# First attention of a four-layer kernel: the column sums of the softmax are folded over the partition halves before one product adds them up

## The chip, the cores and the metric

The kernel runs on one core of one Trainium2 chip. The metric is device time in microseconds (us) of one execution. Three runs of the kernel before gave 839.54, 839.54 and 840.06 us, median 839.54.

## The reference, cut to what matters

Four layers, each an attention-like block and a feed-forward block; the change lies in the attention of layer 0, with 2 batches (b) of 512 tokens at width 256 (the projection works on 16 heads of 128). The product with the values sums over the queries alone, so that each value row is scaled by the column sum of the softmax:

```python
scores = jnp.einsum('bhqd,bhkd->bhqk', q, k) / jnp.sqrt(jnp.float32(D_HEAD))
probs = jax.nn.softmax(scores, axis=-1)
values = jnp.einsum('bhqk,bhkd->bhkd', probs, v)
```

## The kernel before

All engines run hand-written instruction streams that meet at semaphores. The first attention is a loop over 16 heads; TensorE, VectorE, ScalarE, GpSimd and SyncE each have their own function for a head, with an order written out by hand. An f32 matrix product is made of three passes (`product`, lines 99 to 104): each operand is split into a rounded high part and the rest, and high*high, high*low and low*high are added up in PSUM.

Per head there are eight score tiles n = 0..7 of 128 queries by 512 keys, four for each batch. A tile goes round a ring of engines: TensorE writes the scores to one of four PSUM banks (`score`, three passes); VectorE takes the row maximum (`row_max`, line 1522); ScalarE takes the exponential in place with its row sum (`exponent`, line 2153); VectorE inverts the row sum (`invert`, line 1527) and adds the scaled tile to the accumulator `acc[b]` (`accumulate`, lines 1534 and 1537). In VectorE's order `invert` and `accumulate` of tile n-1 stand around `row_max` of tile n. I call that a step: step n runs from one reciprocal (of tile n-1) to the next. Some steps carry one more VectorE operation: `rest_q` (line 1514) in steps 3 and 5, and `values` (line 1545) in steps 0 and 4. A bank may be written again once `accumulate` of the tile four before is done.

Between the scores TensorE projects the next head's q, k and v (six tiles of six passes), ScalarE copies them out of PSUM behind certain exponentials (`queries` behind 1 and 4, `keys` with two copies behind 2 and 5, `value_rows` behind 6 and 7), and GpSimd makes the low parts (`split_qkv`, two operations of 768 columns, and `rest_k`, two of 512).

When the four tiles of a batch are accumulated, `acc[b]` holds 128 query rows by 512 keys, and its sum over the partitions is wanted in all partitions. `split_sums` on GpSimd makes a high part (line 727) and a low part (line 729), and `colsum` on TensorE multiplies both by a matrix of ones (lines 966 and 967) into bank 7; VectorE's `values` then multiplies by v. `colsum(h-1, 1)` comes after score 3 of head h, `colsum(h, 0)` at its end. The last head has no projection; its own sums are taken with `whole=True`, as one f32 product of the unsplit accumulator (line 963). Bank 7 is single, so each `colsum` waits for the `values` before it (`vals_done`). Behind the last head TensorE goes on to the output projection: `out_rows`, first two heads as whole f32 products, then heads in three passes whose low parts GpSimd makes (lines 762 to 770).

SyncE's loop (lines 527 to 531) loads the next-but-one head's weights, 384 KB, when the projection of the head between is done.

Of the kernel before, what the change touches and what calls it, by code (L numbers as in the profile page):

```python
# [24 lines left out]
P = 128  # L25
# [94 lines left out]
def build(nc, a, out, layers=4):  # L120
    ctx = ExitStack()
    with ctx:
# [34 lines left out]
        mhalf = sb("mhalf", [P, 256])  # L157
# [20 lines left out]
        acc_hi = [part(arenaD, 5632 + S * b, S) for b in range(B)]  # L178
        prob = [bank[3 + q][:, :] for q in range(4)]
# [214 lines left out]
        con_in, ident_in, wo_in, zeros_dve = sem("con_in"), sem("ident_in"), sem("wo_in"), sem("zeros_dve")  # L394
# [12 lines left out]
        HALVES, ONES, ZEROS = 1, 2, 3  # L407
        ln_var, ln_rstd, xn_done = sem("ln_var"), sem("ln_rstd"), sem("xn_done")
# [13 lines left out]
        acc_rounded, acc_split, consts_rounded = sem("acc_rounded"), sem("acc_split"), sem("consts_rounded")  # L422
        colsum_ready, vals_done = sem("colsum_ready"), sem("vals_done")
# [19 lines left out]
        gold_done = sem("gold_done")  # L443
# [49 lines left out]
        def _(sp):  # L493
# [14 lines left out]
            sp.wait_ge(zeros_dve, 1)  # L508
# [18 lines left out]
            with sp.Fori(1, NH // 2) as pair:  # L527
                for q in range(2):
                    sp.wait_ge(proj_ready, 12 * pair + 6 * q - 6)
                    sp.dma_start(wqkv[q], a["wqkv"][bass.ds(2 * pair + q, 1)].rearrange("h p (c w) -> (h p) c w", c=DC)  # L530
                                 ).then_inc(wqkv_in[q], 16)
# [112 lines left out]
        def _(pool):  # L644
# [79 lines left out]
            def split_sums(h, b):  # L724

                pool.wait_ge(acc_done, ACC0 + 8 * h + 4 * b + 4)
                pool.tensor_tensor(r(acc_hi[b]), acc[b], ones[:, 0:1].to_broadcast([P, S]), ALU.mult).then_inc(acc_rounded, 1)  # L727
# [31 lines left out]
            split_sums(NH - 2, 1)  # L759
# [13 lines left out]
            pool.wait_ge(slots_zero, 16)  # L773
# [49 lines left out]
            if layers > 2:  # L823
                pool.wait_ge(w2_in, 16)
                v, hi = part(arenaC, 0, DC * (768 + E2)), part(arenaC, 10752, DC * (768 + E2))
                pool.wait_ge(wq_rounded, 1)
                pool.tensor_tensor(r(v), v, rounded(hi), ALU.subtract).then_inc(wq_split, 1)
                rsqrt(2)
                pool.wait_ge(gold_done, 1)
# [50 lines left out]
        def _(pe):  # L880
# [77 lines left out]
            def colsum(h, b, whole=False):  # L958
# [7 lines left out]
                pe.matmul(bank[7][:, :], ones_r[:, :].bitcast(F32R), r(acc_hi[b]), start=True, stop=False)  # L966
                pe.matmul(bank[7][:, :], ones_r[:, :].bitcast(F32R), r(acc[b]), start=False, stop=True).then_inc(colsum_ready, 1)  # L967

            def head(h, q, first=False, last=False):

                for n in range(8):
                    score(h, q, n)
                    if n == 3 + last and not first:
                        colsum(h - 1, 1)
# [8 lines left out]
                    if n == 7:  # L983
                        if last:
                            logits_turn()
                        colsum(h, 0, whole=last)
# [448 lines left out]
        def _(dve):  # L1435
# [62 lines left out]
            dve.memset(arenaB[:, NE * SLOTS // P * D // 2:NE * SLOTS // P * D], 0.0).then_inc(zeros_dve, 1)  # L1498
# [48 lines left out]
            def head(h, q, first=False, last=False):  # L1547
                for n in range(8):
# [20 lines left out]
            dve.wait_ge(slots_zero, 16)  # L1569
# [335 lines left out]
            if layers > 2:  # L1905
# [47 lines left out]
                def following(e, q, between=None, ahead=None):  # L1953

                    for n in range(4):
                        mult(e + 1, 1 - q, n)
                        if isinstance(e, int) and e == 0:
                            golden_part(1, n)
                            if n == 3:
                                dve.sem_inc(gold_done, 1)  # L1960
# [163 lines left out]
        def _(act):  # L2124
# [24 lines left out]

            def exponent(h, n):  # L2150
# [444 lines left out]
```

## Time and profile before

| | |
|---|---|
| median of three runs | 839.54 us |
| span of the profiled execution | 837.9 us |
| TensorE busy (matmul / weight load) | 826.0 / 709.6 us |
| VectorE, ScalarE, GpSimd busy | 624.9, 478.4, 471.2 us |
| step 0 of head 1 to step 0 of head 15 | 35.76 to 238.98 us |
| granted TensorE clock, mean | 1.000 |

The profiled execution has a span of 837.9 us, 1.6 us under the median, which also holds what lies outside the first and last instruction. All times below are from the span's start. A busy TensorE is not TensorE at its peak, since matmuls overlap in the pipeline: what one product costs is read from start to start.

### The profile page before, as it was taken

To read this page: it belongs to the slowest core of one execution; us is meant where nothing else is said; L and a number is where in the kernel's file an instruction comes from. 1 tells how busy PE (TensorE), PEld (TensorE's weight loads), DVE (VectorE), ACT (ScalarE), POOL (GpSimd) and SP (SyncE) were. 2 spreads that over 40 slices of the span, in tenths; PEclk is the share of its full clock that TensorE was granted. 3 is DMA by queue.
4 is the path that set the end of the run, shared out by engine and by line. 5 is a ranking of instruction groups with operands and counts; after the bars stand their busy time and mean duration, and the time that the engine had idled before them with its cause. 6 is when DMAs were issued, how large, how long until landed. Compare 5 with 4: busy or idle time off the path is not lost.

```text
span 837.9 us, 15615 instructions
## 1 busy us (share of the span) xinstructions
PE 826.0 (99%) x5436; PEld 709.6 (85%) x5436; DVE 624.9 (75%) x1267; ACT 478.4 (57%) x953; POOL 471.2 (56%) x327
## 2 busy tenths in 40 slices
PE   8999999999999999999999999999999999999998
PEld 7888888888867899999999888888889988876688
DVE  6899999999997665665567788687676785436767
ACT  3666666666674565655553475743453435367743
POOL 6676767677684855575757021019948316718820
PEclk9999999999999999999999999999999999999999
DMA  8101010000005385556313150011111010030001
GB/s 340 43 20 38 19 38 19 28 28 19 19 1 188 146 283 184 184 166 193 110 32 94 59 201 14 1 52 51 38 38 38 14 63 1 1 151 4 2 2 51
DMA packets 23345, 62.19 MB, mean 74 GB/s; under 512 B 3137, under 2 KB 13633, under 8 KB 20225
## 3 DMA queue, kind: packets, MB, share of 16 engines
q1 hardware_dynamic: 21760, 57.35, 19.8%
q0 software_dynamic: 1536, 4.20, 1.6%
q8 instruction: 30, 0.49, 0.2%
q14 instruction: 19, 0.15, 0.1%
HBM read 50.00 MB, written 8.39 MB: 70 GB/s over the span
## 4 chain that ended last, share of the span: by engine, by line
PE 88%; DVE 6%; POOL 2%; ACT 2%; issue 1%; DMA 1%; SPq 0%; DVEq 0%; POOLq 0%
PE banks L102 26%; PE banks L104 26%; PE banks L103 26%; PE banks L1387 3%; POOL arenaC L875 1%; PE banks L1373 1%; PE banks L1023 1%; PE banks L967 1%; PE banks L966 1%; DVE x L1457 1%; DVE arenaB L1892 1%; PE banks L888 1%; PE banks L1010 1%; PE banks L1056 1%; DMA arenaC<-in_wqkv 1%
## 5 line engine op out<-in xcount | busy, mean ns | idle before, releaser
L2153 ACT ACTIVATE banks<-banks,small 128x512 f32<-128x512 f32 x128 | 84.9, 664 | 70.8 <-DVE small L1522 70.8
L1522 DVE TENSOR_REDUCE small<-banks 128x1 f32<-128x512 f32 x128 | 86.7, 677 | 4.4 <-PE banks L104 4.4
L104 PE MATMUL banks<-arenaC_rounded,arenaD_rounded 128*128 128x512 f32 (+1 forms) x256 | 89.4, 349 | 0.0
L102 PE MATMUL banks<-xnT_rounded,arenaD_rounded 128*128 128x512 f32 x224 | 87.8, 392 | 1.1 <-POOL arenaC_rounded L741 0.9
L103 PE MATMUL banks<-s_tok_rounded,arenaD_rounded 128*128 128x512 f32 x224 | 87.2, 389 | 0.0
L104 PE MATMUL banks<-xnT_rounded,arenaD_rounded 128*128 128x512 f32 x192 | 74.8, 390 | 0.0
L104 PE MATMUL banks<-xnT_rounded,arenaC_rounded 128*128 128x512 f32 x192 | 74.7, 389 | 0.0
L102 PE MATMUL banks<-arenaC_rounded 128*128 128x512 f32 (+1 forms) x192 | 70.9, 369 | 1.2 <-DVE arenaC L1537 0.6
L1537 DVE SCALAR_TENSOR_TENSOR arenaC<-banks,small,arenaC 128x512 f32<-128x512 f32 x96 | 71.2, 741 | 0.0
L103 PE MATMUL banks<-arenaD_rounded,arenaC_rounded 128*128 128x512 f32 (+1 forms) x192 | 67.9, 354 | 0.0
L727 POOL TENSOR_TENSOR arenaD_rounded<-arenaC,ones 128x512 fp32r<-128x512 f32 x30 | 31.3, 1042 | 47.4 <-DVE arenaC L1537 46.5
L102 PE MATMUL banks<-arenaB_rounded,arenaC_rounded 128*128 128x256 f32 (+2 forms) x172 | 55.4, 322 | 0.0
L104 PEld LDWEIGHTS banks<-arenaC_rounded,arenaD_rounded 128*128 128x128 f32 x256 | 48.0, 188 | 5.0
L657 POOL TENSOR_TENSOR rstd<-veps,mhalf 128x2 f32<-128x2 f32 x16 | 12.2, 762 | 69.1 <-DVE veps L1468 69.1
L788 POOL TENSOR_TENSOR arenaD_rounded<-arenaD,arenaB_rounded 128x1024 fp32r<-128x1024 f32 (+1 forms) x12 | 37.6, 3147 | 23.7 <-ACT arenaB_rounded L2217 23.7
L102 PEld LDWEIGHTS banks<-xnT_rounded,arenaD_rounded 128*128 128x128 f32 x224 | 42.0, 188 | 10.0 <-POOL arenaC_rounded L741 1.0
L102 PE MATMUL banks<-xnT_rounded,arenaB_rounded 128*128 128x512 f32 x128 | 50.3, 393 | 0.0
L103 PEld LDWEIGHTS banks<-s_tok_rounded,arenaD_rounded 128*128 128x128 f32 x224 | 42.1, 188 | 8.5
L103 PE MATMUL banks<-arenaC_rounded,arenaB_rounded 128*128 128x320 f32 (+2 forms) x144 | 49.1, 341 | 0.0
L722 POOL TENSOR_TENSOR arenaD_rounded<-arenaD,arenaC_rounded 128x512 fp32r<-128x512 f32 x32 | 41.5, 1297 | 12.6 <-ACT arenaD L2144 12.6
L104 PE MATMUL banks<-arenaB_rounded,arenaC_rounded 128*128 128x256 f32 (+1 forms) x140 | 46.1, 329 | 0.0
L103 PE MATMUL banks<-arenaB_rounded,arenaC_rounded 128*128 128x320 f32 (+2 forms) x140 | 45.8, 327 | 0.0
(445 smaller groups left out, 2689.3 us busy)
## 6 DMA issues: line engine op xcount, KB each, us to landing
arenaD<-in_wexp SPq DMA_DIRECT2D x8, 1060.0 KB, 5.8
arenaD<-in_wexp SPq DMA_DIRECT2D x8, 1024.0 KB
arenaC<-in_wqkv SPq DMA_DIRECT2D x16, 384.0 KB, 3.0
arenaD<-in_wexp SPq DMA_DIRECT2D x8, 512.0 KB, 3.6
slots<-arenaB SPq DMA_DIRECT2D x1, 2560.0 KB, 9.9
arenaB<-in_sw SPq DMA_DIRECT2D x1, 2084.0 KB, 7.5
arenaC<-in_wo SPq DMA_DIRECT2D x1, 2048.0 KB, 15.3
arenaC<-slots SPq DMA_DIRECT2D x8, 256.0 KB, 3.2
```

The lines of the kernel that those rows point to most:

```text
L102: pe.matmul(o, r(lhs[0]), r(rhs[0]), start=start, stop=False)
L103: pe.matmul(o, r(lhs[0]), r(rhs[1]), start=False, stop=False)
L104: return pe.matmul(o, r(lhs[1]), r(rhs[0]), start=False, stop=stop)
L657: pool.tensor_tensor(rstd[:, sl], veps[:, sl], mhalf[:, sl], ALU.pow).then_inc(ln_rstd, 1)
L722: pool.tensor_tensor(r(klo[q][:, sl]), klo[q][:, sl], rounded(kT[q][:, sl]), ALU.subtract).then_inc(klo_done, 1)
L727: pool.tensor_tensor(r(acc_hi[b]), acc[b], ones[:, 0:1].to_broadcast([P, S]), ALU.mult).then_inc(acc_rounded, 1)
L788: pool.tensor_tensor(r(v), v, rounded(h), ALU.subtract).then_inc(w_split, 1)
L875: pool.tensor_tensor(d, d, con[:, C_CAUSAL:C_CAUSAL + P].unsqueeze(1).unsqueeze(1).to_broadcast([P, 2, 2, P]), ALU.mult).then_inc(causal_d ...
L1387: mm = pe.matmul(bank[6 + m % 2][32 * hh:32 * hh + 32, 256 * which + q0 - 256 * h:256 * which + 256], lhs, prob3[u % 4][:, hh, at:at + w], ...
L1522: dve.tensor_reduce(negmax[:, n % 4:n % 4 + 1], bank[3 + n % 4][:, :], AX.X, ALU.max, negate=True).then_inc(max_done, 1)
L1537: ins = dve.scalar_tensor_tensor(acc[n // ST], prob[n % 4], inv, acc[n // ST], ALU.mult, ALU.add)
L2153: act.activation(prob[r], prob[r], ACT.Exp, bias=negmax[:, r:r + 1], accum_out=rowsum[:, r:r + 1]).then_inc(exp_done, 1)
```

## The change

For heads 0 to 14, the sum over partitions is begun outside TensorE:

- SyncE gets two more transfers for each accumulator (`swap_sums`): the lower 64 partitions of `acc[b]` go to the upper half of a buffer `turned_over[b]`, and the upper to the lower half, 128 KB each. They are queued around the weight loads (`load_next`), which keep their condition.
- GpSimd adds `acc[b]` to that buffer (`fold_sums`), so that both halves hold the sum of the two halves. ScalarE rounds it to the high part (`round_sums`), and GpSimd writes the low part over the high part in the lower 64 partitions alone (`rest_sums`). `split_sums` goes.
- `colsum` is one product with ones: partitions 0 to 63 give the low parts, 64 to 127 the high parts.
- `colsum(h-1, 0)` and `colsum(h-1, 1)` come after scores 2 and 6 of head h, the last head too, and `values` in steps 2 and 6 there.
- `round_sums(h-1, 1)` stands behind exponential 3, `round_sums(h, 0)` behind exponential 7 and its `value_rows`.
- VectorE's `accumulate` waits for the fold (first tile of a batch) and, for the last tile, also for the low part of the sum before in that buffer.
- Two semaphores are merged into others, and GpSimd's constant `mhalf` shrinks from 256 to 8 columns to make room.

```diff
+            def swap_sums(h, b):
+                sp.wait_ge(acc_done, ACC0 + 8 * h + 4 * b + 4)
+                for half in range(2):
+                    sp.dma_start(turned_over[b][64 * half:64 * half + 64], acc[b][64 - 64 * half:P - 64 * half]).then_inc(acc_swapped, 16)
+            with sp.Fori(0, NH // 2 - 2) as pair:
                 for q in range(2):
+                    swap_sums(2 * pair + q + 1, 0)
+                    load_next(2 * pair + q + 4, q)
+                    swap_sums(2 * pair + q + 1, 1)
...
+            def fold_sums(h, b):
+                pool.wait_ge(acc_swapped, 64 * h + 32 * b + 32)
+                pool.tensor_tensor(turned_over[b], turned_over[b], acc[b], ALU.add).then_inc(acc_folded, 1)
+            def rest_sums(h, b):
                 pool.wait_ge(acc_rounded, 2 * h + b + 1)
-                pool.tensor_tensor(r(acc[b]), acc[b], rounded(acc_hi[b]), ALU.subtract).then_inc(acc_split, 1)
+                pool.tensor_tensor(r(acc_hi[b][0:64]), turned_over[b][0:64], rounded(acc_hi[b][0:64]), ALU.subtract).then_inc(acc_split, 1)
             def head(h, q, turn, first=False):
                 if not first:
-                    split_sums(h - 1, 1)
-                split_qkv(h + 2, q, turn)
+                    rest_sums(h - 1, 0)
+                if turn is not None:
+                    split_qkv(h + 2, q, turn)
+                if not first:
+                    fold_sums(h - 1, 1)
                 rest_k(h + 1, 1 - q, 0)
-                split_sums(h, 0)
+                if not first:
+                    rest_sums(h - 1, 1)
                 rest_k(h + 1, 1 - q, 1)
+                fold_sums(h, 0)
...
-            split_sums(NH - 3, 1)
-            rest_k(NH - 1, 1, 0)
-            split_sums(NH - 2, 0)
-            rest_k(NH - 1, 1, 1)
+            head(NH - 2, 0, None)
+            rest_sums(NH - 2, 0)
             for b in range(B):
                 sl = slice(b * S, (b + 1) * S)
                 link(pool.tensor_tensor(r(head_hi(LATE)[0][:, sl]), vals[:, LATE, sl], ones[:, 0:1].to_broadcast([P, S]), ALU.mult))
-            split_sums(NH - 2, 1)
+                if b == 0:
+                    fold_sums(NH - 2, 1)
+            rest_sums(NH - 2, 1)
...
                 pe.wait_ge(acc_split, 2 * h + b + 1)
-                pe.matmul(bank[7][:, :], ones_r[:, :].bitcast(F32R), r(acc_hi[b]), start=True, stop=False)
-                pe.matmul(bank[7][:, :], ones_r[:, :].bitcast(F32R), r(acc[b]), start=False, stop=True).then_inc(colsum_ready, 1)
+                pe.matmul(bank[7][:, :], ones_r[:, :].bitcast(F32R), r(acc_hi[b]), start=True, stop=True).then_inc(colsum_ready, 1)
...
-                    if n == 3 + last and not first:
-                        colsum(h - 1, 1)
+                    if n in (2, 6) and not first:
+                        colsum(h - 1, n // 4)
...
+                if n % ST == 0 and (not isinstance(h, int) or h):
+                    dve.wait_ge(acc_folded, 2 * h + n // ST - 1)
+                if n % ST == ST - 1:
+                    if not isinstance(h, int) or 0 < 2 * h + n // ST < 2 * NH - 1:
+                        dve.wait_ge(acc_folded, 2 * h + n // ST)
+                    if not isinstance(h, int) or 0 < h:
+                        dve.wait_ge(acc_split, 2 * h + n // ST - 1)
...
-                    if n == 0 and not first:
-                        values(h - 1, 1 - q, 0)
-                    if n == 4 and not first:
-                        values(h - 1, 1 - q, 1)
+                    if n in (2, 6) and not first:
+                        values(h - 1, 1 - q, n // 4)
...
+            def round_sums(h, b):
+                act.wait_ge(acc_folded, 2 * h + b + 1)
+                act.copy(r(acc_hi[b]), turned_over[b]).then_inc(acc_rounded, 1)
...
+                    if n == 3 and not first:
+                        round_sums(h - 1, 1)
...
+                    if n == 7:
+                        round_sums(h, 0)
```

## Rows read from the trace of the kernel before

**Rows 1.** The page, part 1: busy us (share of the span) xinstructions.

```profile
PE 826.0 (99%) x5436; PEld 709.6 (85%) x5436; DVE 624.9 (75%) x1267; ACT 478.4 (57%) x953; POOL 471.2 (56%) x327
```

**Rows 2.** Windows: one head, and the stretch behind the last head.

```profile
core 0: us, PE busy (x) PEld busy (x) DVE busy (x) ACT busy (x) POOL busy (x), PEclk, DMA share, GB/s
93.10:107.60 14.50, 14.50 (x66) 12.01 (x65) 13.47 (x29) 10.00 (x24) 10.50 (x8) 1.00 0.09 27
249.00:298.00 49.00, 49.00 (x206) 37.20 (x205) 36.17 (x77) 26.50 (x48) 31.09 (x24) 1.00 0.44 158
```

**Rows 3.** Timeline of TensorE: start, us, operation; the same product one head later.

```profile
107.53 0.39 PE L966 MATMUL banks<-arenaD_rounded,ones_r 128*128 128x512 f32 x1
...
107.98 0.39 PE L102 MATMUL banks<-arenaC_rounded 128*128 128x512 f32 x1
...
122.04 0.39 PE L966 MATMUL banks<-arenaD_rounded,ones_r 128*128 128x512 f32 x1
```

**Rows 4.** Timeline of VectorE: head 1 begins; steps 0 to 4 of a head; next head.

```profile
35.76 0.16 DVE L1527 RECIPROCAL small<-small 128x1 f32<-128x1 f32 x1 [0.19 <-ACT banks L2153]
...
108.42 0.16 DVE L1527 RECIPROCAL small<-small 128x1 f32<-128x1 f32 x1 [0.18 <-ACT banks L2153]
108.86 0.69 DVE L1522 TENSOR_REDUCE small<-banks 128x1 f32<-128x512 f32 x1 [0.29 <-PE banks L104]
...
110.73 0.15 DVE L1527 RECIPROCAL small<-small 128x1 f32<-128x1 f32 x1
...
112.32 0.16 DVE L1527 RECIPROCAL small<-small 128x1 f32<-128x1 f32 x1 [0.19 <-ACT banks L2153]
...
113.95 0.16 DVE L1527 RECIPROCAL small<-small 128x1 f32<-128x1 f32 x1 [0.19 <-ACT banks L2153]
...
115.91 0.15 DVE L1527 RECIPROCAL small<-small 128x1 f32<-128x1 f32 x1
...
117.83 0.15 DVE L1527 RECIPROCAL small<-small 128x1 f32<-128x1 f32 x1
...
122.92 0.16 DVE L1527 RECIPROCAL small<-small 128x1 f32<-128x1 f32 x1 [0.19 <-ACT banks L2153]
```

**Rows 5.** Timeline of ScalarE: exponential and value copy; two exponentials with two copies between.

```profile
107.60 0.66 ACT L2153 ACTIVATE banks<-banks,small 128x512 f32<-128x512 f32 x1 [0.34 <-DVE small L1522]
108.28 0.58 ACT L2148 COPY arenaC<-banks 128x512 f32<-128x512 f32 x1
...
113.14 0.66 ACT L2153 ACTIVATE banks<-banks,small 128x512 f32<-128x512 f32 x1 [0.37 <-DVE small L1522]
...
114.77 0.67 ACT L2153 ACTIVATE banks<-banks,small 128x512 f32<-128x512 f32 x1
```

**Rows 6.** Groups of GpSimd by line, 34 to 236 us: count, busy us, mean ns, idle before.

```profile
L722 POOL TENSOR_TENSOR arenaD_rounded<-arenaD,arenaC_rounded 128x512 fp32r<-128x512 f32 x28 | 36.3, 1296 | 10.5 <-ACT arenaD L2144 10.5
...
L716 POOL TENSOR_TENSOR arenaC_rounded<-arenaC,arenaD_rounded 128x768 fp32r<-128x768 f32 x13 | 24.1, 1852 | 1.0
L713 POOL TENSOR_TENSOR arenaD_rounded<-arenaC,ones 128x768 fp32r<-128x768 f32 x13 | 19.1, 1469 | 0.0
```

**Rows 7.** Transfers by line: count, KB each, median us from issue to landing.

```profile
arenaC<-in_wqkv SPq DMA_DIRECT2D x16, 384.0 KB, 3.0
...
arenaB_rounded<-arenaB_rounded SPq DMA_DIRECT2D x2, 256.0 KB, 3.5
...
arenaB_rounded<-arenaD_rounded SPq DMA_DIRECT2D x2, 128.0 KB, 2.0
```

**Rows 8.** Timeline of the last head, all engines.

```profile
238.98 0.16 DVE L1527 RECIPROCAL small<-small 128x1 f32<-128x1 f32 x1 [0.18 <-ACT banks L2153]
...
239.31 0.63 ACT L2191 CAST arenaD_rounded<-arenaC 128x512 fp32r<-128x512 f32 x1
...
243.27 1.30 POOL L762 TENSOR_TENSOR arenaC_rounded<-arenaC,arenaD_rounded 128x512 fp32r<-128x512 f32 x1
...
247.40 0.68 DVE L1545 TENSOR_TENSOR arenaB<-banks,arenaC 128x512 f32<-128x512 f32 x1
...
249.02 1.12 PE L963 MATMUL banks<-arenaC,ones 128*128 128x512 f32 x2
```

More of the change, by code:

```diff
@@ L156, in build @@
         rstd = sb("rstd", [P, NT])
-        mhalf = sb("mhalf", [P, 256])
+        mhalf = sb("mhalf", [P, NT])
+        folds = sb("folds", [P, S])
         ident = con[:, C_ID:C_ID + P]
@@ L178, in build @@
         acc_hi = [part(arenaD, 5632 + S * b, S) for b in range(B)]
+        turned_over = [g_tok[:, :, :].rearrange("p t d -> p (t d)")[:, 1280:1280 + S], folds[:, :]]
         prob = [bank[3 + q][:, :] for q in range(4)]
@@ L393, in build @@
         x_in = [sem(f"x_in{i}") for i in range(NT // 2)]
[L394 removed]
+        con_in, ident_in, wo_in = sem("con_in"), sem("ident_in"), sem("wo_in")
         wqkv_in = [sem(f"wqkv_in{q}") for q in range(2)]
@@ L407, in build @@
         HALVES, ONES, ZEROS = 1, 2, 3
+        ZEROED = 1
         ln_var, ln_rstd, xn_done = sem("ln_var"), sem("ln_rstd"), sem("xn_done")
@@ L422, in build @@
         acc_rounded, acc_split, consts_rounded = sem("acc_rounded"), sem("acc_split"), sem("consts_rounded")
+        acc_swapped, acc_folded = sem("acc_swapped"), sem("acc_folded")
         colsum_ready, vals_done = sem("colsum_ready"), sem("vals_done")
@@ L442, in build @@
         wdown_in = [sem(f"wdown_in{q}") for q in range(2)]
-        gold_done = sem("gold_done")
+        GOLDEN = 2
         had_ready, had_copied, had_done = sem("had_ready"), sem("had_copied"), sem("had_done")
@@ L507, in _ @@
             sp.dma_start(lam_in[:, :, :], a["lam"].to_broadcast([P, 128]).rearrange("p (i n) -> p i n", i=4)).then_inc(vec_in, 16)
-            sp.wait_ge(zeros_dve, 1)
+            sp.wait_ge(slots_zero, ZEROED)
             sp.wait_ge(filled, ZEROS)
@@ L525, in load_bias, with load_next @@
                 sp.dma_start(b2[q], a["b2"][e].to_broadcast([P, D])).then_inc(w2exp0_in[q], 16)
-            with sp.Fori(1, NH // 2) as pair:
-                for q in range(2):
-                    sp.wait_ge(proj_ready, 12 * pair + 6 * q - 6)
-                    sp.dma_start(wqkv[q], a["wqkv"][bass.ds(2 * pair + q, 1)].rearrange("h p (c w) -> (h p) c w", c=DC)
-                                 ).then_inc(wqkv_in[q], 16)
+            def load_next(h, q):
+                sp.wait_ge(proj_ready, 6 * h - 6)
+                src = a["wqkv"][h] if isinstance(h, int) else a["wqkv"][bass.ds(h, 1)].rearrange("h p w -> (h p) w")
+                sp.dma_start(wqkv[q], src.rearrange("p (c w) -> p c w", c=DC)).then_inc(wqkv_in[q], 16)
+            def swap_sums(h, b):
+                sp.wait_ge(acc_done, ACC0 + 8 * h + 4 * b + 4)
+                for half in range(2):
+                    sp.dma_start(turned_over[b][64 * half:64 * half + 64], acc[b][64 - 64 * half:P - 64 * half]).then_inc(acc_swapped, 16)
+            load_next(2, 0)
+            swap_sums(0, 0)
+            load_next(3, 1)
+            swap_sums(0, 1)
+            with sp.Fori(0, NH // 2 - 2) as pair:
+                for q in range(2):
+                    swap_sums(2 * pair + q + 1, 0)
+                    load_next(2 * pair + q + 4, q)
+                    swap_sums(2 * pair + q + 1, 1)
+            for h in (NH - 3, NH - 2):
+                swap_sums(h, 0)
+                swap_sums(h, 1)
             def load_slots(e, q):
@@ L772, in _ @@
             pool.wait_ge(routed, GET_AT)
-            pool.wait_ge(slots_zero, 16)
+            pool.wait_ge(slots_zero, ZEROED + 16)
             for t in range(NT):
@@ L828, in _ @@
                 rsqrt(2)
-                pool.wait_ge(gold_done, 1)
+                pool.wait_ge(dist_done, GOLDEN)
                 rotary_scores()
@@ L982, in head @@
                         logits_rows(n // 5)
[L983 to L986, printed above, removed]
+                    if n == 7 and last:
+                        logits_turn()
+                        colsum(h, 0, whole=True)
             pe.wait_ge(wqkv_split, 1)
@@ L1496, in between @@
                             turned_rest(layer + 1, i - 2)
-            dve.memset(arenaB[:, NE * SLOTS // P * D // 2:NE * SLOTS // P * D], 0.0).then_inc(zeros_dve, 1)
+            dve.memset(arenaB[:, NE * SLOTS // P * D // 2:NE * SLOTS // P * D], 0.0).then_inc(slots_zero, ZEROED)
             for b in range(B):
@@ L1568, in _ @@
             dve.tensor_tensor(r(gate_lo), gate, rounded(gate_hi), ALU.subtract).then_inc(gate_split, 1)
-            dve.wait_ge(slots_zero, 16)
+            dve.wait_ge(slots_zero, ZEROED + 16)
             head(0, 0, first=True)
@@ L1959, in following @@
                             if n == 3:
-                                dve.sem_inc(gold_done, 1)
+                                dve.sem_inc(dist_done, 1)
                         elif n == 1:
```

3 lines of the change are left out of this document (removed).

## The prediction, made before the changed kernel was run

> **What bounds the kernel now.** I read the page's busy times first, then windows over one head and over the stretch behind the last, then the timelines of the engines inside a head, and last the timeline of head 15, where the loop hands over to the output projection. The page shows TensorE busy for 99% of the span and VectorE for 75% [rows 1]; in one head TensorE is busy for all of 14.50 us, VectorE for 13.47, ScalarE for 10.00, GpSimd for 10.50 [rows 2]. So TensorE sets the pace, but VectorE is close behind, and how close is the whole question.
>
> TensorE: from one column-sum product to the same one a head later are 14.51 us [rows 3]. A head has 24 score, 36 projection and 4 column-sum passes, 64, hence 0.2266 us each; two passes in a row take 0.45 [rows 3], which agrees.
>
> The ring of VectorE and ScalarE: a head takes 14.50 us, from 108.42 to 122.92, and in it VectorE waits for TensorE once, 0.29 us before the maximum of step 0 [rows 4]. Without that wait the ring needs 14.21; if the maximum would also have begun under the tail of the 0.16 us reciprocal, some 14.15. The same comes from the steps: plain ones take 1.59 and 1.63 (their reciprocal waits for ScalarE), those with one more operation 1.96 and 1.92 [rows 4]; four of each, at 1.61 and 1.94, make 14.20. The ring is therefore a second bound, only 0.3 us under the first.
>
> **The change part by part.** *Passes.* Two passes leave each head: 62 x 0.2266 = 14.05 us, 0.45 less. Since the ring needs 14.20, TensorE alone no longer decides, and the head falls to the ring's 14.20, 0.30 less.
>
> *Does the new order change the ring?* `values` moves from steps 0 and 4 to 2 and 6: still four steps with one more operation. ScalarE gets two roundings. An exponential begins 0.82 after its step does and the next copy 0.68 after that [rows 4, 5]; an exponential and two copies take 1.63 until the next exponential [rows 5], so a copy needs about 0.48. Behind exponential 7 now stand the value copy and a rounding: 1.63, as long as a plain step leaves (1.61). I cost it at nothing, and at 0.1 a head if a rounding out of SBUF takes the 0.63 that such a copy lasts [rows 8].
>
> *Are the sums in time?* Times from the start of step 0 of head h, steps at 1.6, 3.2, 5.2, 7.1, 8.7, 10.7, 12.6. GpSimd: the rounding of sum (h-1, 0) begins behind the value copy at -0.14 + 0.48 = 0.34 and is done by 0.97; the low part, at 1.30 for 512 columns of two operands, ends at 2.3, `split_qkv` (1.47 + 1.85) at 5.6, the fold of (h-1, 1) at 6.9 [rows 5, 6]. Before it lie the transfers: the accumulator is complete within step 0, by 1.6; a swap of 2 x 128 KB lands after 2.0 (one of 128 KB) to 3.5 (256 KB) [rows 7], so by 5.1, under the splitting. The weight load that SyncE issues ahead of them (3.0 to landing) has its condition as before, and nothing else is queued on SyncE. ScalarE wants to round (h-1, 1) at 5.2 + 0.82 + 0.68 = 6.7, gets the fold at 6.95 and is done with its slot at 7.45, ahead of exponential 4 at 7.9: hidden, with some 0.45 to spare. That wait stands in front of the exponential, and so of the ring: if the cover is gone, each tenth costs 1.4 us over 14 heads. VectorE wants the same fold at 7.8, in step 4. The low part of (h-1, 1) ends at 9.5, behind `rest_k`; TensorE, free to run up to three tiles ahead, has its product after score 6, and `values` in step 6 wants it near 12. The fold of (h, 0) follows the second `rest_k` and ends near 13.9; VectorE asks for it about 14.9. All of GpSimd's work is 6 x 1.30 + 3.32 = 11.1 us of 14.2.
>
> GpSimd pays 1.30 for two operands [rows 6] where VectorE takes 0.68 for `values` at the same size, which reads two operands also [rows 8]. The Trainium skill (GPSIMD Engine Reference, section Engine selection) says to put elementwise work on VectorE, as GpSimd is about twice as slow with two inputs; the trace agrees, 1.9 times. By that rule the two folds would cost the ring 1.4 us a head, while on GpSimd they are covered; so I do not follow it here.
>
> *Sum over the loop.* Step 0 of head 1 is at 35.76 and step 0 of head 15 at 238.98, 203.2 us for 14 heads [rows 4, 8]; 14 x 14.20 = 198.8: 4.4 us earlier. (14.15 would give 5.1; 14.30, with ScalarE's 0.1, 3.0.) Head 0 gives nothing before its step 0 of head 1: without `values` the ring sets it.
>
> *The last head.* There TensorE has no projection and the ring sets the pace, and here the change costs. Before, from step 0 at 238.98: `values` of (14, 1) in step 4 at +8.42, the whole product of head 15 (line 963) at +10.04 [rows 8]. That product needs bank 7, so it waits for those `values`, which now stand in step 6. Three copies stand behind exponential 7 of head 14 (values, the new rounding, the 0.63 copy of line 2191, at +0.33 before [rows 8]): exponential 0 begins at about 0.82 + 0.55 = 1.37, step 1 at 2.16, step 6 at 2.16 + 4 x 1.61 + 1.94 = 10.54, and `values` ends 1.94 later, at 12.5. Line 963 moves from +10.04 to about +12.5: 2.5 us lost. From there TensorE is busy for 49.00 of 49.00 us [rows 2], so the loss is carried on in full; nothing ahead of it can be given back.
>
> GpSimd's low parts for the output (from line 762 on, at +4.29 before [rows 8]) wait behind the low part of (14, 1), which ends near 9.1: seven of them at 1.30 end at 18.2, and TensorE asks for the seventh after ten f32 products (about 0.45 each, from the two of line 963 in 1.12 with their tail) and six passes, 12.5 + 5.9 = 18.4. Just covered; 0 to 0.5. The last head thus costs 2.0 to 3.3.
>
> *The rest* (merged semaphores, a smaller memset, TensorE's product at the end of head 0): nothing on the path.
>
> Sum against the execution's own time: 837.9 - 4.4 + 2.5 = 836.0. It lies 1.64 under the median of 839.54, so the time is 839.54 - 1.9 = 837.6.
>
> **The rivals.** *TensorE alone bounds.* If the ring has slack that a step hides, all 0.45 a head are gained: 14 x 14.05 = 196.7, 6.5 earlier, less 2.5: 835.5. The Trainium skill (Perfetto Trace Analysis, section Identifying the Most-Contended Engine) takes the engine of highest occupancy as the one to optimise first, which would be TensorE here, at 99% [rows 1], and leads to this case. Against it: VectorE waited for TensorE for 0.29 a head and no more [rows 4].
>
> *The gain is eaten in the loop.* ScalarE's added copies and the new waits cost 0.1 to 0.2 a head: 837.6 + 1.4 to 2.8, so 839.0 to 840.4. For it: margins of 0 behind exponential 7 and 0.45 behind exponential 3. Against it: VectorE's reciprocal waits for ScalarE only in plain steps [rows 4].
>
> *Slower: the fold of (h-1, 1) holds ScalarE in front of exponential 4.* It decides from a fold that ends later than 7.4 instead of 6.9; each tenth beyond costs 14 x 0.1. Reached if the swap lands after 6.1, 4.5 us behind the accumulation, or if GpSimd's four operations up to there take 0.15 each more. At 0.3 beyond: 837.6 + 4.2 = 841.8. For it: two 128 KB transfers just behind a 384 KB load on one queue, and a trace that shows no such meeting. Against it: 3.5 as the longest for 256 KB [rows 7].
>
> *The last head's loss is smaller.* If TensorE reaches line 963 with only 1 us lost: 836.1.
>
> **How the numbers follow.** Forecast case 0.45 (836.6 to 838.6), TensorE alone 0.08, eaten 0.25, slower 0.16, smaller loss 0.06. A measurement of this kernel tells about 0.2%, 1.7 us, from no change: 837.9 and 841.2 are the bounds. Of the forecast case two thirds lie under 837.9: 0.30 + 0.08 + 0.06 = 0.44 faster; 0.15 of it and most of the eaten case, 0.22, are the same: 0.37; the slower case and the end of the eaten one: 0.19. The range of 8 in 10 runs from 835.4 to 841.2; the forecast's own is 836.6 to 838.6.
>
> **What would show it.** Right: a head of 14.15 to 14.25 us on VectorE, no wait for TensorE at step 0, TensorE with waits inside the head, line 963 about 12.5 after step 0 of head 15. Wrong: 14.05 with TensorE never idle (first rival); exponential 4 or 0 late behind a rounding (second and third); line 963 near +10 (fourth). I would be wrong altogether if transfers of half the partitions took much longer than the rows of whole ones, or if the waits added on VectorE cost time themselves.

## The result, and the profile after

The changed kernel took 843.1 us (median of 5 runs, 841.41 to 843.5) against 839.94 for the kernel before (5 runs): ratio 1.0037, 95% interval 1.0025 to 1.0049. It is slower, by 3.2 us, where 1.9 us less was forecast; the time lies above the range. The profiled execution spans 841.1 us, 3.2 more than before.

Part 1 of the page of the changed kernel, busy us (share of the span) xinstructions:

```profile
PE 825.0 (98%) x5406; PEld 703.8 (84%) x5406; DVE 626.5 (74%) x1267; ACT 497.1 (59%) x983; POOL 476.0 (57%) x327
```

Against [rows 1], thirty products are gone and thirty ScalarE copies have come (953 to 983 instructions), as the diff says. TensorE is still "busy" for 98%, so this part does not tell where the time went. The last head does. Timeline of VectorE and TensorE of the changed kernel there:

```profile
237.81 0.16 DVE L1556 RECIPROCAL small<-small 128x1 f32<-128x1 f32 x1 [0.19 <-ACT banks L2191]
...
240.25 0.47 PE L997 MATMUL banks<-arenaD_rounded,ones_r 128*128 128x512 f32 x1 [1.13 <-POOL arenaD_rounded L755]
...
247.13 0.47 PE L997 MATMUL banks<-arenaD_rounded,ones_r 128*128 128x512 f32 x1 [1.19 <-POOL arenaD_rounded L755]
...
250.42 2.08 PE L994 MATMUL banks<-arenaC,ones 128*128 128x512 f32 x2 [1.53 <-DVE arenaB L1581]
252.29 4.35 PE L1052 MATMUL banks<-arenaB,arenaC 128*128 128x512 f32 x8
256.08 0.79 PE L102 MATMUL banks<-arenaD_rounded 128*128 128x512 f32 x1
```

Two of these places in the timeline of TensorE of the kernel before (the others are in [rows 8]):

```profile
249.98 3.60 PE L1023 MATMUL banks<-arenaB,arenaC 128*128 128x512 f32 x8
253.01 0.80 PE L102 MATMUL banks<-arenaD_rounded 128*128 128x512 f32 x1
```

Three differences make the whole 3.1 us by which the output projection's first three-pass product is late (253.01 to 256.08):

| | before | after | forecast | measured |
|---|---|---|---|---|
| step 0 of head 15 | 238.98 | 237.81 | -4.4 | -1.2 |
| from there to the whole product (line 963, now 994) | 10.04 | 12.61 | +2.5 | +2.6 |
| from there to the first three-pass product | 3.99 | 5.66 | 0 | +1.7 |

The first line is the failure: a head took (237.81 - 35.42) / 14 = 14.46 us, where 14.52 was the time before and 14.20 the forecast. The last line is a slower TensorE, as the granted clock (the figure behind POOL's) shows in the windows of the changed kernel:

```profile
238.00:250.00 12.00, 8.49 (x38) 4.80 (x37) 10.41 (x22) 10.02 (x24) 8.82 (x8) 1.00 0.09 22
250.00:256.00 6.00, 5.58 (x9) 2.47 (x10) 5.67 (x11) 0.78 (x2) 6.00 (x6) 0.72 0.01 3
256.00:262.00 6.00, 6.00 (x21) 3.75 (x20) 4.53 (x22) 0.47 (x2) 0.89 (x2) 1.00 0.00 0
```

Before, the clock was 1.00 throughout this stretch, and line 963's pair took 1.12 us [rows 8] where line 994's takes 2.08.

**What closes the head.** The timelines of all engines of the changed kernel, from one weight load on SyncE to the next, read as one loop:

```profile
107.33 0.34 SPq L535 DMA_DIRECT2D arenaC<-in_wqkv  x1
107.43 0.16 DVE L1556 RECIPROCAL small<-small 128x1 f32<-128x1 f32 x1 [0.18 <-ACT banks L2191]
...
107.87 0.69 DVE L1551 TENSOR_REDUCE small<-banks 128x1 f32<-128x512 f32 x1 [0.28 <-PE banks L104]
...
110.32 1.47 POOL L736 TENSOR_TENSOR arenaD_rounded<-arenaC,ones 128x768 fp32r<-128x768 f32 x1 [0.55 <-DMA arenaC<-in_wqkv]
...
111.86 1.85 POOL L739 TENSOR_TENSOR arenaC_rounded<-arenaC,arenaD_rounded 128x768 fp32r<-128x768 f32 x1
...
113.67 1.29 POOL L750 TENSOR_TENSOR folds<-folds,arenaC 128x512 f32<-128x512 f32 x1
...
114.93 1.29 POOL L745 TENSOR_TENSOR arenaD_rounded<-arenaD,arenaC_rounded 128x512 fp32r<-128x512 f32 x1
114.99 0.67 DVE L1551 TENSOR_REDUCE small<-banks 128x1 f32<-128x512 f32 x1
115.00 0.62 ACT L2186 CAST arenaD_rounded<-folds 128x512 fp32r<-128x512 f32 x1 [0.44 <-POOL folds L750]
...
115.69 0.66 ACT L2191 ACTIVATE banks<-banks,small 128x512 f32<-128x512 f32 x1
...
116.19 1.28 POOL L755 TENSOR_TENSOR arenaD_rounded<-folds,arenaD_rounded 64x512 fp32r<-64x512 f32 x1
...
117.62 0.47 PE L997 MATMUL banks<-arenaD_rounded,ones_r 128*128 128x512 f32 x1
...
121.10 0.39 PE L104 MATMUL banks<-xnT_rounded,arenaC_rounded 128*128 128x512 f32 x1
...
121.67 0.34 SPq L535 DMA_DIRECT2D arenaC<-in_wqkv  x1
```

SyncE may load the weights once TensorE has ended tile 5 of the projection. The load takes 2.99 us to GpSimd's first operation on it, and GpSimd waits 0.55 for it. The split takes 3.35, fold, `rest_k` and low part 3.95 up to TensorE's column sum (line 997). Behind that stand tile 4, score 7 and tile 5: 4.05 us to the next load. Together 14.34, the distance of the two loads. Over the twelve loads from 34.85 to 194.21 us the distance to the next load is 14.29 to 14.61: the parts for the split (3.35 to 3.37), for fold to column sum (3.92 to 3.96) and for TensorE (4.05 to 4.10) hardly move, the load's own part goes from 2.91 to 3.23, and the distance goes with it. All links belonged to the kernel before except one: there GpSimd's `split_sums(h-1, 1)` stood ahead of the split of the weights. The change puts the fold and the low part behind it, and the column sum from score 3 to score 6, ahead of tiles 4 and 5. So the loop is shut.

VectorE feels it in step 0 of each head. The scores of tile 0 stand behind tile 5 on TensorE, and the row maximum (line 1551) waits for them: it begins 0.24 to 0.48 us behind the reciprocal in heads 2 to 14, and step 0 takes 1.94 on average. With the column sum moved, in the run e6 below, it is 0.11 to 0.12 and 1.67, and the other seven steps of the two kernels agree to about 0.02 each.

In the view of waits of the changed kernel, 36 to 236 us (engine, line, what it waited for: us in total, times, longest), its joints are among the waits that occur 13 times:

```profile
POOL arenaD_rounded L736 <- DMA arenaC<-in_wqkv: 8.0, 13, 0.8
ACT arenaD_rounded L2186 <- POOL folds L750: 7.4, 13, 0.7
...
PEld banks L997 <- issue: 7.1, 13, 0.7
```

No single one is long, 0.6 us a head, since each is a part of the same lag. The number of times alone is no sign of the loop: ScalarE's value copy waits for VectorE's `values` 13 times too, 7.1 us in all, and does so still, 7.7 us, in e6. Only the first head, from step 0 of head 1 to step 0 of head 2, took 14.19: the loop had not gone round yet. The other thirteen took 14.32 to 14.59.

### The profile page after: what moved, and what is told of

Read it like the earlier page. It is cut to its first block, busy times and chain, and to the rows that moved or that the text cites. A ratio compares the mean times of both kernels' runs of the same rounds, so it can differ in the third digit from the quotient of the medians.

```text
span 841.1 us, 15749 instructions
## 1 busy us (share of the span) xinstructions
PE 825.0 (98%) x5406; PEld 703.8 (84%) x5406; DVE 626.5 (74%) x1267; ACT 497.1 (59%) x983; POOL 476.0 (57%) x327
## 4 chain that ended last, share of the span: by engine, by line
PE 64%; POOL 13%; issue 11%; DVE 8%; ACT 3%; DMA 1%; POOLq 0%; SPq 0%; DVEq 0%; ACTq 0%
PE banks L102 18%; PE banks L104 18%; PE banks L103 18%; POOL arenaD_rounded L755 4%; PE banks L1416 3%; POOL arenaD_rounded L736 2%; POOL g_tok L750 2%; POOL folds L750 2%; POOL arenaC L906 1%; POOL arenaD_rounded L745 1%; DVE small L1551 1%; ACT banks L2191 1%; PE banks L1402 1%; DVE x L1486 1%; PE banks L1052 1%
## 5 line engine op out<-in xcount | busy, mean ns | idle before, releaser
L819 POOL TENSOR_TENSOR arenaD_rounded<-arenaD,arenaC_rounded 128x1024 fp32r<-128x1024 f32 (+1 forms) x11 | 32.9, 3011 | 23.5 <-ACT arenaC_rounded L2259 23.5
```

The source lines that it names most:

```text
L819: pool.tensor_tensor(r(v), v, rounded(h), ALU.subtract).then_inc(w_split, 1)
```

## The experiments

"Head" is (step 0 of head 15 - step 0 of head 1) / 14 in the profiled execution; "whole product" is the start of the last head's line 994 (by its number in each kernel) behind step 0 of head 15. Lines of each profile are those of its own kernel.

| run | us (runs) | ratio to before, 95% | head | whole product |
|---|---|---|---|---|
| the change | 843.1 (5) | 1.0037 [1.0025, 1.0049] | 14.456 | 12.61 |
| e1 split last | 841.19 (10) | 1.0013 [1.0004, 1.0023] | 14.245 | 12.62 |
| e2 whole (14, 1) | 839.32 (10) | 0.9994 [0.9984, 1.0003] | 14.476 | 10.52 |
| e3 both | 836.59 (5) | 0.9963 [0.9949, 0.9977] | 14.244 | 10.50 |
| e4 busy, 18 products | 842.51 (6) | 1.0032 [1.0019, 1.0045] | 14.445 | 13.71 |
| e4b busy, 8 products | 840.79 (10) | 1.0015 [1.0005, 1.0024] | 14.412 | 12.61 |
| e5 rounding later | 853.98 (2) | 1.0173 [1.0152, 1.0193] | 15.186 | |
| e6 column sum later | 839.74 (10) | 1.0004 [0.9995, 1.0014] | 14.199 | 12.62 |
| e7 e3, e6 and copy later | 835.84 (4) | 0.9957 [0.9941, 0.9974] | 14.241 | 10.10 |
| e8 as e7, split first | 835.6 (4) | 0.9951 [0.9935, 0.9968] | 14.201 | 10.10 |
| e9 fewer passes | 840.55 (8) | 1.0004 [0.9994, 1.0015] | 14.197 | |
| e10 load late | 920.1 (1) | | 19.826 | |
| e11 load late, e1 and e6 | 840.47 (1) | | 14.236 | |

### Cutting and shortening the loop: e1 and e6

e1 lets GpSimd split the weights behind the low part, so that the sums no longer wait for the load:

```diff
             def head(h, q, turn, first=False):
                 if not first:
                     rest_sums(h - 1, 0)
-                if turn is not None:
-                    split_qkv(h + 2, q, turn)
                 if not first:
                     fold_sums(h - 1, 1)
                 rest_k(h + 1, 1 - q, 0)
                 if not first:
                     rest_sums(h - 1, 1)
+                if turn is not None:
+                    split_qkv(h + 2, q, turn)
                 rest_k(h + 1, 1 - q, 1)
```

> The changed kernel with one edit: in GpSimd's order for a head, split_qkv stands behind rest_sums(h-1, 1) instead of ahead of fold_sums(h-1, 1). Theory (a closed chain sets the head: weight load issued when TensorE ends the head's projection, 3.0 to landing, split_qkv 3.35, fold, rest_k and low part 1.27 each, column-sum product, then 3.6 us of TensorE work to the end of the projection, 14.4 in all): the chain is opened, a head falls from 14.46 to the 14.2 of the ring, step 0 of head 15 comes 3.6 us earlier and the time is near 839.5. Rival 1 (ScalarE's roundings stand in front of exponentials): nothing changes, 843. Rival 2 (the added waits and transfers themselves cost the ring time): nothing changes, 843.

The head fell to 14.245. The time fell by 1.9 us and not by the 3.6 expected: the head stays 0.05 above the ring, 0.6 us in all, and the trace of e1 comes to step 0 of head 1 at 36.04 where that of the changed kernel has 35.42 (the traces of the table lie between 35.28 and 36.05 there). e6 leaves GpSimd as it is and takes tile 4 out of the loop's other end, by putting the column sum behind it. The loop then has six passes less, 14.34 - 1.36 = 13.0 us, which is under the ring:

```diff
-                    if n in (2, 6) and not first:
+                    if n in ((2, 6) if last else (2,)) and not first:
                         colsum(h - 1, n // 4)
...
                         project_tile(h + 1, 1 - q, tile)
+                    if n == 6 and not first and not last:
+                        colsum(h - 1, 1)
```

> The changed kernel with one edit: in the heads before the last, TensorE's column-sum product (h-1, 1) stands behind projection tile 4 instead of ahead of it. GpSimd's and ScalarE's orders are as in the changed kernel, fold and rounding come as late as there. Theory 1 (closed chain): the tile's 1.36 us leave the chain, 14.4 falls under the ring's 14.2, a head takes 14.2 and the time falls by 3 us to 840.1, like the run that moved split_qkv. Theory 2 (fold holds exponential 4): a head stays at 14.46, 843.

14.199, the forecast's 14.20. Timeline of VectorE of e6, a step 0:

```profile
120.71 0.17 DVE L1558 RECIPROCAL small<-small 128x1 f32<-128x1 f32 x1 [0.19 <-ACT banks L2193]
120.83 0.69 DVE L1553 TENSOR_REDUCE small<-banks 128x1 f32<-128x512 f32 x1
...
122.39 0.16 DVE L1558 RECIPROCAL small<-small 128x1 f32<-128x1 f32 x1 [0.21 <-ACT banks L2193]
```

In its waits over the same stretch GpSimd's wait for the load is down from 8.0 us to 0.9 (4 times, 0.3 at most), and ScalarE's for the fold is halved and costs nothing:

```profile
ACT arenaD_rounded L2188 <- POOL folds L750: 3.6, 11, 0.5
PEld banks L997 <- issue: 3.4, 13, 0.3
```

Two edits at two joints, with nothing in common but the loop, give nearly the same. e1 stays 0.05 above e6, in step 0 (1.72 against 1.67). There GpSimd's first fold of the head waits for the swap, 2 us in each of 14 heads, and the split stands behind it, so the second fold comes late: in the head that begins at 121.49 it ends at 121.83, and the rounding ahead of exponential 0 begins at 121.87, 0.51 behind the value copy, in e6 0.46.

### Lengthening it: e5 and e10

e5 puts `round_sums(h-1, 1)` behind exponential 4:

```diff
-                    if n == 3 and not first:
+                    if n == (3 if last else 4) and not first:
                         round_sums(h - 1, 1)
```

> The changed kernel with one edit: in the heads before the last, ScalarE's rounding of sum (h-1, 1) stands behind exponential 4 instead of ahead of it. Theory 1 (the closed chain from weight load through split_qkv, fold and low part to TensorE's column-sum product and back to the end of the projection sets the head): the low part now begins behind exponential 4, at about 9.6 after step 0 instead of 8.8, so the chain gets longer and a head takes 14.9 to 15.0 us; about 7 us slower, 850. Theory 2 (the rounding that waits for the fold holds exponential 4, and so the ring): the hold is gone, a head falls to 14.2, 840.

15.186: a rounding that waits for nothing there makes the head longer, which a theory of ScalarE held up before exponential 4 excludes. The size was missed by 0.2. The low part begins 3.34 us behind the start of the fold on average, not 2.50, which is the 0.8 expected, and the other parts of the loop stand; but 14.9 to 15.0 added it to less than the 14.46 on top of which it comes. e10 only delays the load, on SyncE:

```diff
             swap_sums(0, 0)
+            swap_sums(0, 1)
             load_next(3, 1)
-            swap_sums(0, 1)
...
                     swap_sums(2 * pair + q + 1, 0)
-                    load_next(2 * pair + q + 4, q)
                     swap_sums(2 * pair + q + 1, 1)
+                    load_next(2 * pair + q + 4, q)
```

> The changed kernel with one edit on SyncE: the load of the next weights stands behind both swaps of the head, not between them. So it is issued behind the second swap's two transfers (109.25 + 1.10 us in the changed kernel's profile) and not at 107.33: 3.0 us later. Theory 1 (a closed chain of load, split, fold, rounded sum and low part sets the head): from the load's issue 3.0 to landing, 3.35 for the split, 1.3 for the fold, 0.7 for the rounding in front of exponential 4, then 7.9 from there to the last accumulation of the head and 1.1 for the swap's issue: 17.4 us a head, so some 41 us more in all. Theory 2 (the load is hidden, what costs is TensorE's order around the column sum and nothing that comes from SyncE): 14.4 to 14.6 us a head.

20.4 us a head in the middle of the loop, 5.9 more than the change, for a load 3 us later. Theory 2 falls; theory 1 has the cause and misses the size by 3 us. Timeline of SyncE, GpSimd and TensorE of e10:

```profile
117.89 0.35 SPq L535 DMA_DIRECT2D arenaC<-in_wqkv  x1
...
120.86 1.47 POOL L736 TENSOR_TENSOR arenaD_rounded<-arenaC,ones 128x768 fp32r<-128x768 f32 x1 [3.96 <-DMA arenaC<-in_wqkv]
...
128.06 0.77 PE L997 MATMUL banks<-arenaD_rounded,ones_r 128*128 128x512 f32 x1 [3.20 <-POOL arenaD_rounded L755]
128.63 0.63 PE L102 MATMUL banks<-xnT_rounded,arenaD_rounded 128*128 128x512 f32 x1
...
133.75 0.55 PE L102 MATMUL banks<-xnT_rounded,arenaD_rounded 128*128 128x512 f32 x1
134.14 0.39 PE L103 MATMUL banks<-s_tok_rounded,arenaD_rounded 128*128 128x512 f32 x1
...
138.25 0.35 SPq L535 DMA_DIRECT2D arenaC<-in_wqkv  x1
```

The sum in the expectation goes from the rounding over ScalarE's exponential 4 to the last accumulation. In the trace that accumulation waits for TensorE: the row maxima ahead of it wait 1.88 and 1.09 us for their scores (at 132.71 and 135.50). TensorE had waited 3.20 us for the low part, and the twelve passes behind that wait took 5.12 us, 0.427 each, instead of 0.2266, at a granted clock of 0.50 from 128.6 to 133.8 us: 2.4 us, most of what was missed, and so in the last ten of the 13 heads with such a wait.

e11 has the same late load, with the split last and the column sum behind tile 4 (the diffs of e1, e6 and e10 together):

> The same late load, in the kernel in which the column sum stands behind tile 4 and GpSimd splits the weights behind the low part of the previous head's second half. Theory 1: the load lands at some 113.4 on the clock of the changed kernel's profile, GpSimd comes to the split at about 116.2, so 3.0 us more cost nothing: 14.20 to 14.25 us a head. Theory 2 (a load that is 3 us late costs wherever the split stands, as TensorE waits for the split weights): 15 us a head or more.

14.236 us, as in e7, which has the same order without the delay (14.241). Timeline of SyncE and GpSimd of e11; the split begins without a wait:

```profile
110.05 0.35 SPq L535 DMA_DIRECT2D arenaC<-in_wqkv  x1
...
114.64 1.28 POOL L755 TENSOR_TENSOR arenaD_rounded<-folds,arenaD_rounded 64x512 fp32r<-64x512 f32 x1 [0.16 <-ACT arenaD_rounded L2188]
115.88 1.46 POOL L736 TENSOR_TENSOR arenaD_rounded<-arenaC,ones 128x768 fp32r<-128x768 f32 x1
```

The same delay that costs 5.9 us a head in the loop costs nothing outside it.

### What is under the loop: e9

e9 is e6 without the third pass of the projection tiles in the heads after the first, so that part of the computation is missing and TensorE has 50 passes a head, not 62:

```diff
-                    mm = product(pe, bank[n % 3][:, :], ...)
+                    if first:
+                        mm = product(pe, bank[n % 3][:, :], ...)
+                    else:
+                        w_hi = wqkv_hi[q][:, c, w * DH:(w + 1) * DH]
+                        pe.matmul(..., r(w_hi), r(xnT[...]), start=c == 0, stop=False)
+                        mm = pe.matmul(..., r(w_hi), r(xlo[...]), start=False, stop=c == DC - 1)
```

> The changed kernel with the column sum behind tile 4, and with the third pass (low weights by high x) of the projection tiles left out in the heads after the first, so this part of the computation is missing: 12 passes a head less of 62. Theory 1 (with the chain open, the ring of VectorE and ScalarE bounds the head at 14.20 us, TensorE's 62 passes, 14.05 us, lie beneath it): the head stays at 14.1 to 14.2 us, TensorE's busy time falls and its idle time grows by as much. Theory 2 (TensorE still shares in the bound, through the order of its scores and tiles): the head falls by 0.5 us or more, towards 13.7 us and less.

14.197: no change at all. Windows over the loop, e6 first:

```profile
36.00:236.00 200.00, 199.53 (x873) 162.68 (x871) 188.92 (x394) 158.51 (x367) 150.02 (x111) 1.00 0.25 62
```

and e9:

```profile
36.00:236.00 200.00, 169.00 (x700) 127.07 (x699) 189.17 (x394) 158.49 (x368) 148.74 (x111) 1.00 0.24 61
```

TensorE loses 30.5 busy us and the head keeps its time; VectorE's 189 of 200 stay. So with the loop out of the way it is the ring of VectorE and ScalarE that sets 14.20, and an engine shown as busy for 199.53 of 200 us was not the bound. The Trainium skill (Perfetto Trace Analysis, Identifying the Most-Contended Engine) would optimise the engine of highest occupancy first, though it judges TensorE's headroom by MFU and the busy share of its weight loads; here the weight loads stood at 162.68 of 200, less than VectorE, and that reading agrees with e9 where the plain one does not.

### The last head and the clock: e2, e4, e4b

e2 takes the sum of (14, 1) as one f32 product of the accumulator, behind score 4, with `values` in step 4 as before the change (its swap, fold, rounding and low part go):

```diff
-                    if n in (2, 6) and not first:
-                        colsum(h - 1, n // 4)
+                    if n in (2, 4 if last else 6) and not first:
+                        colsum(h - 1, n // 4, whole=last and n == 4)
...
-                    if n in (2, 6) and not first:
+                    if n in (2, 4 if last else 6) and not first:
                         values(h - 1, 1 - q, n // 4)
```

> The changed kernel with one edit in the last head alone: the sum (14, 1) is taken as one f32 product of the unsplit accumulator after score 4, with values in step 4, so without its swap, fold, rounding and low part. Theory (line 994 waits for those values): line 994 about 10 us behind step 0 of head 15 instead of 12.6, TensorE idles less ahead of it, the granted clock stays at 1.00 in the stretch behind and the products there take what they took before; 2.5 + 1.7 = 4.2 us less than the changed kernel's 843.1, so 838.9. The loop is untouched, 14.46 a head. Rival (the stretch behind waits for GpSimd's low parts or for something else that stays late): less than 1 us gained, above 842.

The whole product comes 10.52 behind step 0, 2.1 earlier, and the clock in the window 250 to 256 us is back at 1.00; the time falls by 3.8 with the head unchanged at 14.48. How much of it is the clock, e4 and e4b ask: they put f32 products of ones, which nobody reads, in TensorE's two waits (8 ahead of score 6's column sum and 10 ahead of the whole product; in e4b 4 and 4):

```diff
+                    if last and n == 6:
+                        for _ in range(8):
+                            pe.matmul(bank[2][:, 256:256 + P], ones[:, :], ones[:, :], start=True, stop=True)
                     if n in (2, 6) and not first:
                         colsum(h - 1, n // 4)
...
                         logits_turn()
+                        for _ in range(10):
+                            pe.matmul(bank[2][:, 256:256 + P], ones[:, :], ones[:, :], start=True, stop=True)
                         colsum(h, 0, whole=True)
```

> The changed kernel with products that nobody reads (ones by ones, 128 columns, into an unused part of bank 2) in TensorE's two long waits of the last head: 8 ahead of the product of sum (14, 1) and 10 ahead of line 994. The waits stay. Theory (the two waits let the granted clock fall, 0.92 over 240 to 262 us, and the f32 products behind run slow): the clock stays at 1.00, lines 994 and 1052 take 1.1 and 3.6 us again, 1.7 us less than the changed kernel: 841.4. Rival (those products are slow for another reason, such as a late operand): unchanged, 843.1, clock or no clock.

> As the run with products that nobody reads in TensorE's two long waits of the last head, but 4 and 4 of them instead of 8 and 10, so that the last end before the values are there and line 994 is not pushed back (it was, from 12.6 to 13.7 behind step 0 of head 15). Theory: the granted clock stays at 1.00, line 994 at 12.6, its products at full speed, 1.7 us under the changed kernel's 843.1: 841.4. Rival: the shorter stretch of products doesn't hold the clock: 843.

In e4 the clock held at 1.00, but eighteen products were too many: the whole product starts 1.1 later and gives most of the gain back. In e4b it starts where it did. Timeline and then windows of e4b:

```profile
249.98 1.13 PE L994 MATMUL banks<-arenaC,ones 128*128 128x512 f32 x2 [0.43 <-DVE arenaB L1586]
250.94 3.60 PE L1057 MATMUL banks<-arenaB,arenaC 128*128 128x512 f32 x8
```

```profile
250.00:256.00 6.00, 6.00 (x18) 3.31 (x19) 5.57 (x12) 0.78 (x2) 5.92 (x7) 1.00 0.00 0
```

The wait ahead of line 994 is 0.43 instead of 1.53, the pair takes 1.13 instead of 2.08, line 1057 3.60 instead of 4.35, and the time falls by 2.3 us (0.6 of it a loop that took 14.41). All ten runs of e4b had a mean clock of 0.999 or 1.000. Without the filling it differs from run to run: of ten of e1, the two at 1.000 took 838.83 and 839.03 us, the eight at 0.996 to 0.998 took 840.42 to 841.93; of the change itself, 841.41 at 1.000 and 842.98 to 843.50 below. So the clock costs some 2 us, in most runs.

### Together: e3, e7, e8

e3 is e1 and e2:

> Both edits together, that of GpSimd's order and that of the last head. If the two losses are separate: 843.1 - 3.6 - 4.2 = 835.3. If one hides the other: near the better of the two alone, 838.9.

836.59, 3.2 us under the kernel before in its set (839.76). It is 6.5 under the change, where 7.8 was expected if the losses add; the part of e1 came short as above. e7 adds e6 and moves the early copy of the output weights from ahead of exponential 0 of the last head to behind it:

```diff
-            act.copy(r(early_wo_hi), wo[:, WHOLE:LATE, :]).then_inc(vals_rounded, 1)
             head(NH - 1, 1, last=True)
...
                     if last:
+                        if n == 0:
+                            act.copy(r(early_wo_hi), wo[:, WHOLE:LATE, :]).then_inc(vals_rounded, 1)
```

> The version with both edits (split_qkv behind the low part of (h-1, 1); sum (14, 1) as one f32 product), 836.6, with two more: the column-sum product (h-1, 1) behind projection tile 4, and the copy of line 2233 (weights of the output projection) behind exponential 0 of the last head instead of ahead of it. Theory: a head is at the ring's 14.2 already and stays; exponential 0 of head 15 comes 0.5 earlier, so 836.1. If TensorE still had a share in the head's 14.24: up to 0.1 a head less, 835.

The copy is worth 0.4: the whole product at +10.10, not +10.50. e8 drops e1's order again, since e6 alone brings the loop under the ring ("open" in the expectation is that, a loop that no longer decides):

> The changed kernel with three edits: the column sum of the previous head's second half stands behind tile 4 in TensorE's order, in the last head the sum of head 14's second half is one float32 product behind score 4, and the early copy of the output weights stands behind exponential 0 of the last head. GpSimd's order is that of the changed kernel: the split of the next weights first. Theory 1 (a closed chain of load, split, fold, low part, column sum and projection tiles 4 and 5 set the head; with the column sum behind tile 4 it is open, and GpSimd's order is free): 14.20 us a head as in the run with the column sum moved alone, so 0.04 x 14 = 0.6 us under the run that has the split last as well: 835.2 to 835.5 us, line 991 +10.1 us behind step 0 of the last head. Theory 2 (GpSimd's order costs by itself, the split ahead of the fold holding up the rounded sums): 14.25 us a head or more, 836 us or more.

The head is 14.201, as theory 1 says (step 0 is 1.68, with e1's order 1.72), and the time 835.6, 4.4 us or 0.5% under the kernel before in its set (840.05). Between e7 and e8 the intervals do not tell; the head in the profile does.

## Why the prediction was wrong, step by step

**Passes and ring: the terms were right.** Two passes leave each head, and the ring's floor is 14.20: e6 and e8 measured 14.20, and e9 that TensorE has no share in it. The rival "TensorE alone bounds" falls with that. That the ring agrees to 0.01 is in part luck: the rounding behind exponential 7, costed at nothing, lengthens step 0 to 1.67, so that the four plain steps of e6 make 6.49 where I had 6.44, and the other four make 7.71 where I had 7.76.

**"Are the sums in time?": the step that failed.** The sentence was: "The weight load that SyncE issues ahead of them (3.0 to landing) has its condition as before, and nothing else is queued on SyncE." The condition's text is as before, but what it hangs on had moved: it waits for tile 5, and tile 5 now stands behind a column sum that stands behind the split of the weights of the load before. I counted each engine from step 0 of the head and took the weights as there; GpSimd's split ended at +6.2 (the fold behind it begins at 113.67, step 0 at 107.43) where I had 5.6, the fold at +7.5 where I had 6.9. Adding up the loop from the rows at hand (3.0 for the load [rows 7], 1.47 + 1.85 and three times 1.30 for GpSimd [rows 6], 16 passes at 0.2266 behind it) gives 13.85 without any hand-over, 0.35 under the ring: close enough that some 0.1 for each of five hand-overs would have shown it. The loop's gain, "4.4 us earlier", came out at 0.8 in the 14 heads, and at 1.2 with what the execution was ahead at step 0 of head 1 (35.42 against 35.76). With e6 the 14 heads take 4.4 less than before: 14.516 - 14.199 in each.

**The slower rival saw the late fold, not what it does.** The fold ended later than 7.4, and the rounding waited for it by 0.44 in the head shown. But exponential 4 was not held: it begins 0.70 behind its row maximum (114.99 to 115.69), as exponential 3 does (113.08 to 113.78), and step 4 takes 1.61 where e6 has 1.59. The head is lost in step 0, through TensorE. Neither the swap nor GpSimd's pace was late, as that rival wanted, and its price, each tenth of the wait 1.4 us, was wrong: e6 still waits there 3.6 us in all and is at 14.20.

**Last head: right.** Forecast +2.5 for the whole product; measured +2.6 (12.61 against 10.04), with the mechanism named: e2, with `values` back in step 4, undoes 2.1 of it, and e7 shows the 0.4 of the third copy on ScalarE. The fourth rival falls. The 0 to 0.5 allowed for GpSimd's low parts did not come: behind 256.08 the timeline shows TensorE without a wait up to 300 us.

**TensorE's clock: a term that was missing.** I carried the stretch behind line 963 over as it was. The wait ahead of the whole product, 1.53 us, was part of my own forecast (line 963 waits for `values`), and the clock of 1.00 in [rows 2] belongs to a stretch that TensorE enters without a wait of that length. It cost 1.7 us in the profiled execution.

So: -1.2 + 2.6 + 1.7 = +3.1 against the span's +3.2. The forecast was -1.9; of the 5.0 between them step 0 of head 15 has 3.2 (the loop cost 3.6, and 0.3 was gained ahead of it), the clock 1.7 and the last head 0.1.

## What to carry to other kernels

When work moves behind a wait, follow the wait round: if what it waits for comes, over other engines, from the work that now stands behind it, the loop's length is a bound on the period of its own, and it belongs beside the busiest engine and the longest ring. Add up such a loop with its hand-overs before calling a load "as before"; here it was taken out by moving one step on the engine that closes it (one column sum behind one projection tile). At the seam between a loop and the stretch that follows, cost TensorE's new waits twice: once for themselves and once for the clock behind them.

## What the hardware showed that I had not expected

TensorE's clock fell to its lower level, 1.2 GHz, within a kernel that keeps it busy for 98% of the time. The changed kernel's waits of 1.13, 1.19 and 1.53 us in the last head, with products between them, were followed by a granted clock of 0.72 from 250 to 256 us, in most runs and not in all; in e10, one wait of 3.20 us in a head was followed by twelve passes at 0.427 us instead of 0.2266, at a granted clock of 0.50. The Trainium skill (TensorE: Matmul & The Clock Gate, Part 1) says that the half rate is the default and that activity releases it, so that waiting costs again in what follows; these runs agree, 0.427 / 0.2266 being 1.9. e4b shows that products whose results nobody reads can pay: eight of them gave 1.7 us back.
